# First attention of a transformer kernel: GpSimd's weight steps spread over four rounds, the last round's feed-forward turnings set apart

**Trace summary.** One profiled execution on the slowest core, in us unless ns is written; L12 is line 12 of the kernel. 1 busy time (PEld: TensorE's weight loads), 2 busy tenths in 40 slices (PEclk: granted clock), 3 DMA queues, 4 the chain that ended last, 5 costly groups with the idle time before them and its releaser, 6 DMA issues. The chain is left out here.

```text
span 739.3 us, 15587 instructions
## 1 busy us (share of the span) xinstructions
PE 641.6 (87%) x5538; PEld 534.8 (72%) x5538; DVE 464.7 (63%) x1246; ACT 354.4 (48%) x991; POOL 281.0 (38%) x276
## 2 busy tenths in 40 slices
PE   5698899999999999999679369999967799988995
PEld 5676778878787887888569246666646688887885
DVE  5669777575767658577748468778766733344431
ACT  3365456465656646565644135655532222254431
POOL 3055557343434433334310074434500177015662
PEclk8999999999999999999999679999985699999999
DMA  9210500000000000000027623433310011325311
GB/s 290 66 65 1 96 2 1 7 0 7 0 7 0 7 0 0 0 0 1 1 74 197 178 71 84 109 89 90 83 43 31 8 51 31 77 65 139 51 16 18
DMA packets 54698, 38.02 MB, mean 51 GB/s; under 512 B 4853, under 2 KB 49961, under 8 KB 54652
## 3 DMA queue, kind: packets, MB, share of 16 engines
q1 hardware_dynamic: 46924, 28.67, 14.3%
q0 software_dynamic: 7152, 7.51, 5.4%
q10 hardware_dynamic: 576, 1.25, 0.5%
HBM read 16.56 MB, written 6.38 MB: 31 GB/s over the span
## 5 line engine op out<-in xcount | busy, mean ns | idle before, releaser
L378 POOL TENSOR_TENSOR probs<-probs,rec 128x1024 f32<-128x1024 f32 x64 | 121.2, 1894 | 217.7 <-DVE rec L854 217.7
L464 ACT ACTIVATE probs<-psS,nmx 128x256 f32<-128x256 f32 x256 | 118.2, 481 | 3.4 <-DVE nmx L845 3.3
L2239 DVE TENSOR_TENSOR m_a<-m_s,m_psU 128x256 f32<-128x256 f32 (+1 forms) x96 | 42.2, 443 | 66.0 <-ACT m_s L2054 65.8
L845 DVE TENSOR_REDUCE nmx<-psS 128x4 f32<-128x1024 f32 x64 | 77.6, 1214 | 1.1 <-PE psS L615 1.1
L2054 ACT ACTIVATE m_s<-m_psG 128x256 f32<-128x256 f32 (+1 forms) x96 | 38.3, 402 | 83.0 <-PE m_psU L1947 83.0
L615 PE MATMUL psS<-k,q 64*128 64x256 f32 x512 | 72.3, 402 | 3.4 <-ACT probs L464 3.4
L626 PE MATMUL psT<-ident,probs 128*128 128x128 f32 x512 | 67.3, 275 | 0.0
L474 ACT COPY probs<-psT 128x512 f32<-128x512 f32 x64 | 37.5, 586 | 53.7 <-PE psT L626 51.1
L452 ACT ACTIVATE q<-psM,cols 128x256 f32<-128x256 f32 x64 | 26.9, 471 | 73.6 <-PE psM L551 73.5
L642 PE MATMUL psM<-probs,v 128*64 128x128 f32 x512 | 53.4, 284 | 9.1 <-DVE probs L850 7.0
L1932 POOL DMA_INDIRECT out<-m_eo,m_token x24 | 38.0, 1583 | 57.2 <-ACT m_eo L2070 34.0
(11 more groups left out here) (295 smaller groups left out, 1646.5 us busy)
## 6 DMA issues: line engine op xcount, KB each, us to landing
s_kc<-k1T SPq DMA_DIRECT2D x16, 256.0 KB
s_k_blocks<-k1T SPq DMA_DIRECT2D x64, 48.0 KB
s_q_blocks<-s_q1T POOLq DMA_DIRECT2D x64, 48.0 KB, 2.2
sgu_raw<-in_L_ffn_rg SPq DMA_DIRECT2D x8, 256.0 KB, 3.5
sgu_raw<-in_L_ffn_ru SPq DMA_DIRECT2D x8, 256.0 KB, 4.1
rd<-in_L_ffn_rd SPq DMA_DIRECT2D x8, 256.0 KB, 4.9
s_k_blocks<-zeros SPq DMA_DIRECT2D x1, 2048.0 KB, 13.7
s_q_blocks<-zeros SPq DMA_DIRECT2D x1, 2048.0 KB, 9.8
```

Of the source, the lines that this page charges most:

```text
L378: pool.tensor_tensor(part, part, rec[:, unit % 2, :].rearrange("p (h k) -> p h k", k=1).to_broadcast([P, 4, 256]), ALU.mult).then_inc(prob ...
L464: last = act.activation(pr[:, slot, r, i, :], psS[:, unit, r, 256 * i:256 * i + 256], ACT.Exp, bias=nmx[:, unit, h:h + 1], accum_out=total ...
L845: dve.tensor_reduce(nmx[:, unit, :], psS[:, unit, :, :].rearrange("p r (i k) -> p (r i) k", i=2), AX_X, ALU.max, negate=True).then_inc(max ...
L2239: dve.tensor_tensor(dst, s[:, k % 2, 0:n], psU[:, k % 2, 0:n], ALU.mult).then_inc(a_ready, 1)
```

**Old kernel.**

- time, median of 3 runs: 740.61 us (740.6 to 741.57)
- the profiled execution: 741.1 us, span of its trace 739.3 us
- TensorE busy, share of the span: 641.6 us, 87%
- VectorE busy: 464.7 us, 63%
- ScalarE busy: 354.4 us, 48%
- GpSimd busy: 281.0 us, 38%
- mean granted TensorE clock: 0.947 of full speed

**Task.**

```
x = x + xattn0(layernorm(x), ctx, ctx)      # 16 heads of 64; 128 keys of the context and 128 memory keys
x = x + ffn0(layernorm(x))                  # weights (q - 128) * scale, silu(h @ w1 + b1) @ w2, times 0.5
x = x + xattn1(layernorm(x), ctx)           # 16 heads of 8
x = x + moe(x)                              # 8 experts, top 2, capacity, and a shared expert
```

```
q, k, v = h @ wq + bq, ctx @ wk + bk, ctx @ wv + bv
k, v = concat(k, mk), concat(v, mv)         # memory of 128 rows
out = softmax(q @ k.T / sqrt(64)) @ v       # for each head
x = x + out @ wo + bo
```

**Patch.**

- GpSimd does one weight step behind every second scaling, over 32 scalings, where it did one behind each of 16. VectorE's wait for the feed-forward weights stands behind round 1 instead of round 0, and its loop begins at round 2.
- In the last round the second front transposes stand in step 6 instead of step 5 (so in step 6 they come ahead of the first feed-forward products), with the order of the PSUM banks to match.
- ScalarE scales a front half ahead of the step's exponentials instead of behind them.
- VectorE takes the remainders of a front half at the end of a step (5 and 7) instead of at the start (5 and 6), and the second norms at the end of step 5 behind the first remainders, instead of at the end of step 4.

```diff
--- before.py
+++ after.py
@@ -130,8 +130,8 @@
 FILLS_BEFORE = ["xt", "q0", "k0", "v0", "q1", "k1", "v1", "wo", "q2", "k2", "v2", "ka", "q3", "k3", "kb"]
 FILLS_ROUND = ["pv0", "v3", "xt", "wo", "pv1", "k0", "q0", "pv2", "v0", "pv3", "k1", "q1",
                "ka", "pv4", "v1", "pv5", "k2", "q2", "kb", "pv6", "v2", "pv7", "k3", "q3"]
-FILLS_LAST = ["pv0", "v3", "wo", "pv1", "pv2", "pv3", "pv4", "f0", "pv5", "f1", "pv6", "pv7", "pv8", "wo'"]
-FRONT_AT = 4
+FILLS_LAST = ["pv0", "v3", "wo", "pv1", "pv2", "pv3", "pv4", "f0", "pv5", "pv6", "f1", "pv7", "pv8", "wo'"]
+FRONT_AT = (4, 6)
 HALVED = ["xt", "ka", "kb"]
 FILLS_ABSENT_FIRST = 2
 
@@ -402,11 +402,11 @@
                 elif step < 15:
                     m.split_shared(pool, step - 12)
 
-            for quad in range(16):
+            for quad in range(32):
                 scale_probs(quad, quad % 4)
-                if quad:
-                    weights_of_ffn(quad - 1)
-            with pool.Fori(4, 2 * PAIRS) as four:
+                if quad and quad % 2 == 0:
+                    weights_of_ffn(quad // 2 - 1)
+            with pool.Fori(8, 2 * PAIRS) as four:
                 for unit in range(4):
                     scale_probs(four * 4 + unit, unit)
 
@@ -512,10 +512,10 @@
                     copy_pT(r, g, quad)
                     if g in (3, 5) and not r.last:
                         hi_of_fill(r, "ka" if g == 3 else "kb")
+                    if r.last and g in FRONT_AT:
+                        scale_front(r, FRONT_AT.index(g))
                     if not (r.last and g >= 6):
                         exps(quad + 2, (g + 2) % 4)
-                    if r.last and g in (FRONT_AT, FRONT_AT + 1):
-                        scale_front(r, g - FRONT_AT)
                     if r.last and g == 6:
                         act.activation(touched[:], cols[:, 0:1], ACT.Silu)
 
@@ -725,9 +725,9 @@
                             project_q_or_k(r, f"q{mm}")
                         if g in (2, 4, 6):
                             project_v(r, mm - 1)
-                    elif g in (FRONT_AT, FRONT_AT + 1):
-                        transpose_front(r, g - FRONT_AT)
-                    elif g >= 6:
+                    elif g in FRONT_AT:
+                        transpose_front(r, FRONT_AT.index(g))
+                    if r.last and g >= 6:
                         up_front(2 * (g - 6))
                         up_front(2 * (g - 6) + 1)
                     transpose_probs(g % 4, quad)
@@ -914,8 +914,6 @@
                         lo_of_fill(r, "ka" if g == 4 else "kb", r.pair)
                     if g == 1 and not r.first:
                         residual_and_v1(r, "wo", True, False, r.pair)
-                    if r.last and g in (FRONT_AT + 1, FRONT_AT + 2):
-                        lo_of_front(r, g - FRONT_AT - 1)
                     if r.last and g < 7:
                         dve.wait_ge(probs_scaled, quad)
                         invert_total(quad + 1, (g + 1) % 2)
@@ -963,15 +961,19 @@
                             early.step()
                             early.step()
                             norms_front(r, 0)
-                        elif g == FRONT_AT:
+                        elif g == FRONT_AT[0] + 1:
+                            lo_of_front(r, 0)
                             norms_front(r, 1)
+                        elif g == FRONT_AT[1] + 1:
+                            lo_of_front(r, 1)
             rest, early = RowStatistics(dve, chain, m, 4, B), RowStatistics(dve, chain, m, 0, EARLY, both=True)
             LAST_BUT_ONE = Round(PAIRS - 2)
             attention_round(rounds[0])
+            attention_round(Round(1))
 
             dve.wait_ge(ffn_set, 1)
-            with dve.Fori(1, PAIRS - 2) as pair:
-                chain.loop(pair, 1, CHAINED_1)
+            with dve.Fori(2, PAIRS - 2) as pair:
+                chain.loop(pair, 2, CHAINED_1)
                 attention_round(Round(pair))
                 chain.end(PAIRS - 2)
             attention_round(LAST_BUT_ONE)
```

**Forecast.** The prediction took TensorE to bound the first attention. Its sum was 740.6 + 2.7 (round 2's stall) + 0.2 (last round) = 743.5 us; it predicted 743.4 us, range 740.8 to 744.8, with slower at 0.68.

**After the run.** New time over old: 1.0076, so slower.

The kernel after takes 747.02 us (median of 4 runs, 746.51 to 747.63), the kernel before 740.61: ratio 1.0076, 95% interval 1.005 to 1.0103: slower by 0.8%, little but clear of the noise. The profiled execution has a span of 745.8 us where that of before has 739.3.

The account below looks back on a forecast made before the run.

Parts of the forecast that it names:

- The spreading removes no wait: First attention: spreading GpSimd's weight steps over four rounds is worth nothing, since GpSimd idled ahead of nearly every scaling.
- The zeros are set near 119.4 us: GpSimd's memset behind the fifteenth scaling: the zeros are set near 119.4 us instead of 79.
- TensorE stalls about 2.9 us, of which 2.7 stay: Middle of round 2: TensorE awaits the context load queued behind the zero fill, about 2.9 us, little regained: +2.7.
- The last round: +0.2: Last round: second front transposes lose 1.76 us of wait, but wait for second norms; exponentials start 1.4 later: about +0.2.
- The other side: Context load overtakes the fill, landing in 2 to 4 us, and the last round shortens: 739 us; chance of faster 0.12.

**Why the time rose, and why the prediction was too low.**

The forecast was slower, 743.4 us within 740.8 to 744.8; the kernel took 747.0. The main cause it named was the right one, and both its terms were too small: the stall by its length and by the slower clock behind it, the last round by the clock alone. The forecast had no term for TensorE's clock.

**The cause.** Spreading GpSimd's steps moved a small memset of zeros from 79 to 119 us. SyncE waits for it, sends 1.57 MB of zeros to HBM, and then, on the same queue, the 128 KB of context that TensorE needs at 127 us. The small load took 11.6 us, where alone on the queue it takes 2.2 and in the kernel before took 4.1, and the round in which TensorE waited for it, round 2, grew by 5.8 us. Moving the memset of the zeros (and that of ones beside it) alone, in the kernel before, made it slower by 0.41% (0.21 to 0.60); putting the two back in the kernel after took the loss away (0.9993 of before, 0.9973 to 1.0013); so did issuing the context load ahead of the wait for the zeros (1.0021 of before, 0.9995 to 1.0047). On the queue, the Trainium skill, "DMA: Bandwidth & Descriptors", section "Two DMAs through the same engine are not ordered", says that descriptors of one queue on one DMA engine start in order, though a later one may complete before an earlier one has finished writing. The trace is in keeping with the first: issued 0.8 us behind the fill, the context landed at 131.3 us and the fill at 131.1.

**"The spreading removes no wait."** Right. With the steps spread and only the two memsets early, the kernel took 742.2 us where that of before took 741.9, and round 2 lasted 42.4 us in both. GpSimd's work was hidden in either form.

**"The zeros are set near 119.4 us."** Right: SyncE issued the fill at 118.92.

**"TensorE stalls about 2.9 us, of which 2.7 stay."** This is the step that failed, by size. The wait itself was 3.89 us: the fill needed 12.2 us instead of the 10.8 taken from before, and TensorE was ready at 127.5 instead of 127.7. Then came what the sum did not have: behind the stall TensorE ran for some microseconds at the lower of its two clock levels (mean granted clock 0.66 of full speed from 132 to 137 us), and eight transposes and eight score products took 3.79 us instead of 2.17. That is 3.89 + 1.62 = 5.5 of the 5.8 us by which the round grew. The Trainium skill, "TensorE: Matmul & The Clock Gate", section "HAM oscillation — how this bites in real kernels", names waits for DMA as what throws TensorE back to the lower clock in the middle of a kernel; this trace agrees, with 1.6 us on top of 3.9.

**"The last round: +0.2."** The step failed by size here too: it measured 2.7 us. The waits came out near the forecast. The wait of 1.76 us that the change removes did go, others grew, and in the one trace of the new order in which the clock held until step 6, TensorE's waits came to 8.1 us from step 4 to the output projection, in the kernel before to 7.8: +0.3. But they stand together. The second norms now follow the first remainders on VectorE and the exponentials the front scaling on ScalarE (no run took the two apart): TensorE waited 2.4 to 3.1 us in one piece ahead of step 6's products and 0.4 to 0.6 soon after, and in each of the four traced kernels with the new order the granted clock fell there; in none of the three with the old order did it. That fall is the other 1.5 us. From the round's second scaling to its last output projection the old order took 38.4 us, or 39.7 where the clock had fallen earlier, in step 4; the new order 40.2 without and 41.1 with that earlier fall, which the kernel after had. So the new order costs 1.4 to 1.8 us at this place, nearly all of it by the clock. In the whole time it is hardly seen: with the last round's part alone the ratio was 1.0020 (1.0000 to 1.0039).

**The rest.** Where the experts begin the kernel was 8.3 us late, at the end 6.5: the experts' first products took 54.6 us instead of 56.5. In five other kernels that share this code they took 55.4 to 57.2 us, so it may be spread of the executions; what sets it was not tried, and whether it belongs to the change stays open.

**The other side, "the context load overtakes the fill, landing in its usual 2 to 4 us".** It did not, in any of seven traces. The 4 us were a warning already: that was the load of the same round in the kernel before, issued 7 us behind the fill, and it landed 0.3 us after it. Loads alone on the queue took 2.0 to 2.2.

**What to carry to other kernels.**

Before moving a small step to a later place, follow its semaphore: who waits for it, and what is issued behind that wait on the same queue. A bulk transfer that nobody needs soon belongs behind the small loads with a date, not ahead of them; here turning round two issues gave back the loss, within the noise. And price a stall of TensorE with the slow rows behind it, not by the wait alone.

**What the hardware showed that was not expected.**

- The clock did not fall at every like wait. In step 4 of the last round, up to which TensorE's order is the same in all kernels, it waits 1.1 and then 1.3 us; the clock fell there in four of the seven profiles and held in three, and the fall cost 1.3 us in the old order. It did not simply go with the lateness: it fell where the round began 0.6, 1.4, 5.4 and 6.8 us later than before, and held at 0, 1.0 and 6.4. What decides it is open.
- The zero fill took 10.8 to 12.7 us for 1.57 MB; in the kernel after it moved about 300 GB/s in the first of its microseconds, and from the third on 130 to 190 until it ran out, taken in slices of 1 us.
- A small load behind the fill on one queue was never through before it: 128 KB landed 0.1 to 0.8 us after the 1.57 MB in all seven traces, however late it was issued. Alone it needs 2.0 to 2.2 us.
- With the context ahead of it, the fill ran from 120 to 131 us beside a TensorE at full clock, and the round was not longer for it.
